# Turning 48 of the 64 output pieces by transposing DMA transfers in place of TensorE, in an eight-core transformer layer kernel

## What was changed

Pieces 0 to 47 are no longer turned by TensorE. SyncE issues transposing transfers that read bufA and write bf16 into free columns beside the buffers of x: four transfers of 128 x 256 for two pieces at a time in the first half (double buffered, two pairs), and four of 128 x 1024 for eight pieces at a time in the second. VectorE adds them from SBUF instead of PSUM. The x buffers of the first half go from four to two, so that SyncE now waits for the store of a piece to land before it loads the piece two later into the same buffer. The pieces of the first half are added in units 60 to 75 instead of 58 to 75, those of the second half from unit 123 on instead of 122. The last 16 pieces are still turned by TensorE, in the last unit two after each of four products.

```diff
--- before.py
+++ after.py
@@ -34,7 +34,7 @@
     "mt0", "mt1", "wal0", "wal1", "wal2", "wal3",
     "cbs", "cbl0", "cbl1", "cbl2", "cbl3", "isl", "qr0", "qr1", "ql", "ow0", "ow1", "wbl0", "wbl1",
     "wl0", "wl1", "wl2", "xp0", "xp1", "xp2", "xp3", "rp0", "rp1", "rp2", "rp3",
-    "xr0", "xr1", "rr0", "rr1", "rr2", "rr3", "gx0", "gx1", "gx2", "gx3", "qo0", "qo1", "qo2", "qo3",
+    "tr0", "tr1", "xr0", "xr1", "rr0", "rr1", "rr2", "rr3", "gx0", "gx1", "qo0", "qo1",
 ) + tuple(f"hx{i}" for i in range(16)) + tuple(f"ho{i}" for i in range(16)) + (
 
     "g_ident",
@@ -217,16 +217,14 @@
 
 def pieces_in(u):
 
-    if 58 <= u < 62:
-        return {4: u - 58}
-    if 62 <= u < 76:
-        return {1: 2 * u - 120, 4: 2 * u - 119}
-    if 122 <= u < 126:
-        return {j: 4 * u - 456 + n for n, j in enumerate((1, 2, 4, 5))}
+    if 60 <= u < 76:
+        return {1: [2 * u - 120], 4: [2 * u - 119]}
+    if 123 <= u < 126:
+        return {j: [4 * u - 460 + n] for n, j in enumerate((1, 2, 4, 5))}
     if u == 126:
-        return {j: 47 + j for j in range(1, 6)}
+        return {0: [44], 1: [45], 2: [46, 47], 4: [48], 5: [49]}
     if u == 127:
-        return {0: 53, 1: 54, 2: 55, 3: 56, 4: 57}
+        return {0: [50, 51], 1: [52, 53], 2: [54, 55], 3: [56, 57]}
     return {}
 
 
@@ -548,8 +546,22 @@
 
     def xo(n):
         if n < 32:
-            return strip((7, 13, 14, 15)[n % 4]).bitcast(F32)
+            return strip((7, 13)[n % 2]).bitcast(F32)
         return bufB[:, (n % 16) * D:(n % 16) * D + 1024].bitcast(F32)
+
+    def tb(n):
+
+        if n < 32:
+            return strip(14 + n // 2 % 2)[:, n % 2 * 512:n % 2 * 512 + 512]
+        c = n % 16 * D + 1024
+        return bufB[:, c:c + 512]
+
+    def tbs(n, j, num):
+
+        if n < 32:
+            return bass.AP(bufA, (14 + n // 2 % 2) * D + 1024 + j * 128,
+                           [[NT * D, 128], [512, num], [1, 128]])
+        return bass.AP(bufB, n % 16 * D + 1024 + j * 128, [[NT * D, 128], [D, num], [1, 128]])
 
     def last_piece(n):
 
@@ -649,7 +661,7 @@
             if i + 3 < NT:
                 park_x(i + 3)
             park_r(i)
-        for i, n in ((14, 0), (11, 1), (13, 2), (15, 3)):
+        for i, n in ((14, 0), (11, 1)):
             e.wait_ge(s[f"rp{i % 4}"], 16 * (i // 4 + 1))
             e.dma_start(out=two(xo(n)), in_=piece(d_x_t, n)).then_inc(s[f"gx{n}"], 16)
         e.wait_ge(s["p_p"], 7 * 56)
@@ -658,16 +670,34 @@
                 e.wait_ge(s[f"xp{ORD.index(m + 3) % 4}"], 64)
                 e.dma_start(out=bass.AP(bufB, m * D, [[NT * D, 128], [D, 4], [1, 1024]]),
                             in_=d_x1p[:, m:m + 4]).then_inc(s[f"xr{b}"], 16)
+        for j in range(4):
+            e.wait_ge(s[f"rp{j}"], 64)
+
+        def turn(n, num):
+
+
+            if n % 8 == 0 or n == 2:
+                e.wait_ge(s["v_rd"], reads_before(pair_end(n) + 1))
+            if 4 <= n < 32:
+                e.wait_ge(s["v_f"], n - 2)
+            p0, t = n % 32 // 8 * 2, n % 8
+            for j, m in enumerate((p0, p0 + 1, p0 + 8, p0 + 9)):
+                e.dma_start_transpose(out=tbs(n, j, num), in_=A(m, t * 128, (t + num) * 128)
+                                      ).then_inc(s["tr0" if n < 32 else "tr1"], 16)
+
+        turn(0, 2)
+        e.wait_ge(s["tr0"], 64)
+        turn(2, 2)
         for n in range(32):
             e.wait_ge(s["v_f"], n + 1)
-            e.dma_start(out=piece(d_out_t, n), in_=two(xo(n))).then_inc(s[f"qo{n % 4}"], 16)
-            if 2 <= n < 30:
-                e.wait_ge(s[f"qo{(n - 2) % 4}"], 16 * ((n - 2) // 4 + 1))
+            e.dma_start(out=piece(d_out_t, n), in_=two(xo(n))).then_inc(s[f"qo{n % 2}"], 16)
+            if n < 30:
+                e.wait_ge(s[f"qo{n % 2}"], 16 * (n // 2 + 1))
                 e.dma_start(out=two(xo(n + 2)), in_=piece(d_x_t, n + 2)).then_inc(
-                    s[f"gx{(n + 2) % 4}"], 16)
-            if n == 7:
-                for j in range(4):
-                    e.wait_ge(s[f"rp{j}"], 64)
+                    s[f"gx{n % 2}"], 16)
+            if n % 2 and n < 29:
+                e.wait_ge(s["tr0"], 32 * (n + 3))
+                turn(n + 3, 2)
             if n % 8 == 7:
                 for m in (n // 8 * 2, n // 8 * 2 + 8):
                     e.dma_start(out=bass.AP(bufA, m * D, [[NT * D, 128], [D, 2], [1, 1024]]),
@@ -675,6 +705,7 @@
         e.wait_ge(s["p_p"], 7 * 120)
         for n in range(16):
             e.dma_start(out=two(xo(32 + n)), in_=piece(d_x_t, 32 + n)).then_inc(s[f"hx{n}"], 16)
+        turn(32, 8)
         for n in range(32):
             e.wait_ge(s["v_f"], 33 + n)
             e.dma_start(out=piece(d_out_t, 32 + n), in_=two(xo(32 + n))).then_inc(
@@ -683,8 +714,10 @@
                 e.wait_ge(s[f"ho{n - 2}"], 16)
                 e.dma_start(out=two(xo(46 + n)), in_=piece(d_x_t, 46 + n)).then_inc(
                     s[f"hx{(n + 14) % 16}"], 16)
-        for i in range(4):
-            e.wait_ge(s[f"qo{i}"], 128)
+            if n == 3:
+                turn(40, 8)
+        for i in range(2):
+            e.wait_ge(s[f"qo{i}"], 256)
         for i in range(16):
             e.wait_ge(s[f"ho{i}"], 32)
 
@@ -1031,7 +1064,7 @@
                 tiles = [(m, n % 8) for m in (p0, p0 + 1, p0 + 8, p0 + 9)]
                 if n % 8 == 0:
                     e.wait_ge(s["v_rd"], reads_before(pair_end(n) + 1))
-            if 2 <= n < 62:
+            if 50 <= n < 62:
                 e.wait_ge(s["v_f"], n - 1)
             for j, (m, t) in enumerate(tiles):
                 i = e.matmul(turned(n)[:, j * 128:(j + 1) * 128], A(m, t * 128, t * 128 + 128),
@@ -1112,8 +1145,9 @@
                                  start=(k == 0 and j in (0, 1, 3)),
                                  stop=(k == 7), skip_group_check=(j not in (0, 1, 3)))
                 i.then_inc(s["p_p"], 1)
-                if j in turns:
-                    turn(turns[j])
+                for n in turns.get(j, ()):
+                    if n >= 48:
+                        turn(n)
         for n in range(61, 64):
             turn(n)
 
@@ -1377,12 +1411,18 @@
                                        ).then_inc(s["v_e"], 1)
 
         def finish(n):
-            e.wait_ge(s["p_f"], n + 1)
             if n < 32:
-                e.wait_ge(s[f"gx{n % 4}"], 16 * (n // 4 + 1))
+                e.wait_ge(s["tr0"], 64 * (n // 2 + 1))
+            elif n < 48:
+                e.wait_ge(s["tr1"], 64 * (n // 8 - 3))
+            else:
+                e.wait_ge(s["p_f"], n - 47)
+            if n < 32:
+                e.wait_ge(s[f"gx{n % 2}"], 16 * (n // 2 + 1))
             else:
                 e.wait_ge(s[f"hx{n % 16}"], 16 * (n // 16 - 1))
-            e.tensor_tensor(xo(n), turned(n), xo(n), ALU.add).then_inc(s["v_f"], 1)
+            e.tensor_tensor(xo(n), tb(n) if n < 48 else turned(n), xo(n), ALU.add
+                            ).then_inc(s["v_f"], 1)
 
         e.wait_ge(s["v_e"], 32)
         for u in range(NU):
@@ -1415,15 +1455,15 @@
                 out = buf(0)
                 e.wait_ge(s["a_cp"], 3 * n_up + 1)
                 read(1, out, 1, t1f)
-                if 1 in turns:
-                    finish(turns[1])
+                for n in turns.get(1, ()):
+                    finish(n)
                 for j in range(4):
                     wsum(u + 1, j)
                 out = buf(1)
                 e.wait_ge(s["a_cp"], 3 * n_up + 3)
                 read(4, out, 0, t5f)
-                if 4 in turns:
-                    finish(turns[4])
+                for n in turns.get(4, ()):
+                    finish(n)
                 out = buf(2)
                 e.wait_ge(s["a_cp"], 3 * n_up + 2)
                 read(5, out, 2, t2f)
@@ -1432,25 +1472,25 @@
                 e.wait_ge(s[f"rr{p // 2}"], 32)
             read(0, R_(0, 0, p), 0, R_(0, 0, p))
             wsum(u + 1, 0)
-            if 0 in turns:
-                finish(turns[0])
+            for n in turns.get(0, ()):
+                finish(n)
             e.wait_ge(s["v_rd"], n_rd + 1)
             read(1, R_(0, 0, p), 1, R_(0, 0, p))
             wsum(u + 1, 1)
-            if 1 in turns:
-                finish(turns[1])
+            for n in turns.get(1, ()):
+                finish(n)
             read(2, R_(0, 1, p), 0, R_(0, 1, p))
             wsum(u + 1, 2)
-            if 2 in turns:
-                finish(turns[2])
+            for n in turns.get(2, ()):
+                finish(n)
             read(3, R_(1, 1, p), 2, R_(1, 1, p))
             wsum(u + 1, 3)
-            if 3 in turns:
-                finish(turns[3])
+            for n in turns.get(3, ()):
+                finish(n)
             e.wait_ge(s["v_rd"], n_rd + 4)
             read(4, R_(1, 1, p), 0, R_(1, 1, p))
-            if 4 in turns:
-                finish(turns[4])
+            for n in turns.get(4, ()):
+                finish(n)
             if u == NU - 1:
                 finish(58)
             if 59 <= u < 63:
```

(4 more changed lines are left out.)

## The program it belongs to

```python
xn = layernorm(x)                                   # x: [8, 2048, 2048] f32
# attention block: layernorm, in_w, state-space heads, out_w, then the wide MLP
h = layernorm(xn, ln1_w, ln1_b) @ in_w + in_b
y = ssm_heads(h, A, Bm, Cm, Dm) @ out_w + out_b
r = xn + y
m = gelu(layernorm(r, ln2_w, ln2_b) @ w1 + b1) @ w2 + b2      # hidden size 8192
# expert block: top 2 of 8 experts of rank 128
e = sum_k combine[:, k] * (xn @ Wa[k] @ Wb[k])
out = x + (r + m) + e                               # [8, 2048, 2048] f32
```

## Where the time went without the edit

| | |
|---|---|
| measured times | 2470.96, 2522.24, 2637.0 us (median 2522.24) |
| profiled execution | 2472.33 us, span of its slowest core 2470.8 us |
| spans of the eight cores | 2462.5 to 2470.8 us |
| granted TensorE clock, mean of a core | 0.994 to 0.996 |
| busy share: TensorE, VectorE, ScalarE, GpSimd | 97%, 53%, 22%, 8% |
| DMA engines, hardware queue (SyncE) | 80.35 MB, 10.3% of 16 engines |
| DMA engines, software queue (GpSimd) | 162.59 MB, 38.9% of 16 engines |

### Its profile

One profiled execution on the slowest core, in us unless ns is written; L12 is line 12 of the kernel. 1 busy time (PEld: TensorE's weight loads), 2 busy tenths in 40 slices (PEclk: granted clock), 3 DMA queues, 4 the chain that ended last, 5 costly groups with the idle time before them and its releaser, 6 DMA issues.

```text
span 2470.8 us, 35238 instructions; the slowest of 8 cores (2462.5 to 2470.8 us)
## 1 busy us (share of the span) xinstructions
PE 2403.2 (97%) x12280; PEld 1121.0 (45%) x12280; DVE 1314.1 (53%) x2095; ACT 550.2 (22%) x783; POOL 198.5 (8%) x344
## 2 busy tenths in 40 slices
PE   5999999999998999999999999999999999999999
PEld 3544444444443444444444444444444444444444
DVE  6510044445566864555554554575665565555566
ACT  4511233321113323003103103202302301301300
POOL 0000000000000000010000000100001100000000
PEclk9999999999999999999999999999999999999999
DMA  9430132324221654455555444668874555554487
GB/s 240 121 58 7 27 58 59 61 60 111 34 43 35 141 123 86 86 87 90 88 92 88 86 86 86 143 137 186 199 155 86 87 87 91 90 89 87 86 177 216
DMA packets 118618, 245.19 MB, mean 99 GB/s; under 512 B 12841, under 2 KB 55849, under 8 KB 115890
## 3 DMA queue, kind: packets, MB, share of 16 engines
q0 software_dynamic: 61472, 162.59, 38.9%
q1 hardware_dynamic: 56978, 80.35, 10.3%
HBM read 376.07 MB, written 29.40 MB: 164 GB/s over the span
## 4 chain that ended last, share of the span: by engine, by line
PE 95%; DVE 2%; issue 1%; DMA 1%; ACT 1%; SPq 0%; DVEq 0%; ACTq 0%; POOLq 0%
PE pt_a L1110 49%; PE pt_b L1110 13%; PE pt_a L817 8%; PE pt_a L974 4%; PE pt_b L974 4%; PE pt_b L958 4%; PE pt_a L997 2%; PE pt_b L997 2%; PE pt_a L931 1%; DMA pool<-in_w_p 1%; PE pt_a L845 1%; PE pt_b L892 1%; PE pt_b L1037 1%; PE pt_a L933 1%; PE pt_b L785 1%
## 5 line engine op out<-in xcount | busy, mean ns | idle before, releaser
L1402 DVE TENSOR_TENSOR bufA<-pt_a,bufA 128x512 bf16<-128x512 f32 (+1 forms) x480 | 332.0, 692 | 441.6 <-PE pt_a L1110 438.5
L1110 PE MATMUL pt_a<-bufB,pool 128*128 128x512 bf16 x2248 | 507.2, 379 | 0.1
L1110 PE MATMUL pt_a<-pool 128*128 128x512 bf16 x1536 | 347.5, 379 | 0.0
L1110 PEld LDWEIGHTS pt_a<-bufB,pool 128*128 128x128 bf16 x2248 | 219.5, 98 | 262.8 <-issue 0.5
L1586 ACT ACTIVATE bufA<-pt_a 128x512 f32<-128x512 f32 x160 | 95.5, 597 | 819.2 <-PE pt_a L1110 819.2
L1110 PE MATMUL pt_a<-bufB,bufA 128*128 128x512 bf16 x1080 | 245.7, 379 | 0.0
L817 PE MATMUL pt_a<-bufA,pool 128*128 128x512 bf16 x1024 | 231.8, 388 | 2.8 <-DVE pool L1217 2.7
L1110 PEld LDWEIGHTS pt_a<-pool 128*128 128x128 bf16 x1536 | 149.6, 98 | 177.3 <-issue 0.4
L1589 ACT ACTIVATE pool<-bufA,b_c 128x512 bf16<-128x512 f32 x192 | 138.6, 722 | 310.8 <-DVE bufA L1402 310.8
L1402 DVE TENSOR_TENSOR bufA<-pt_b,bufA 128x512 bf16<-128x512 f32 (+1 forms) x160 | 110.7, 692 | 148.2 <-PE pt_b L1110 148.0
L1110 PE MATMUL pt_a<-pool,bufA 128*128 128x512 bf16 x768 | 173.6, 379 | 0.0
(11 more groups left out here) (194 smaller groups left out, 2292.8 us busy)
## 6 DMA issues: line engine op xcount, KB each, us to landing
pool<-w_p POOLq DMA_DIRECT2D x172, 512.0 KB, 7.0
bufA<-w_p POOLq DMA_DIRECT2D x84, 512.0 KB, 7.1
pool<-x SPq DMA_DIRECT2D x16, 1024.0 KB, 9.3
pool<-in_w_p POOLq DMA_DIRECT2D x16, 512.0 KB, 7.6
pool<-out_w_p POOLq DMA_DIRECT2D x16, 512.0 KB, 5.2
bufA<-x SPq DMA_DIRECT2D x32, 256.0 KB, 5.0
out<-bufA SPq DMA_DIRECT2D x32, 256.0 KB, 4.7
bufB<-x SPq DMA_DIRECT2D x32, 256.0 KB, 11.3
```

What stands on the lines that cost most here:

```text
L1110: i = e.matmul(bank(u, x), wblk(u, b)[:, k * 128:(k + 1) * 128], X_(name, k) if up else H_(name, k), start=(k == 0 and j in (0, 1, 3)), st ...
L1402: e.tensor_tensor(out, bank(u, x), other, ALU.add).then_inc(s["v_rd"], 1)
```

## Timing with the edit

New time over old: 1.0488, so slower.

The changed kernel is slower: the ratio to the kernel before is 1.0488, with a 95% interval of 1.0466 to 1.0511. It takes 2587 to 2599 us against 2470 to 2472 us. Both medians, 2607.94 us after and 2496.8 us before, contain executions in which one die ran at a lower clock; the ratios and the times given here leave those out.

What follows compares the result with a forecast made beforehand. TensorE was taken to bound the stretch, with SyncE's round longer than a unit after the change. From 2471 us: 23 added, 7 and 3.5 saved, 2 lost in the last unit, giving 2485 us, range 2458 to 2550.

Steps and rivals of the forecast that it cites:

- What bounds the stretch, and the saving: Stretch of the 48 pieces: TensorE bounds it; 0.22 us saved per piece, at most 10.6 us, 7.0 in the first half.
- Where the cost lies: First half, SyncE's queue: two stores landing, two loads and four transposing transfers take 13.0 us, longer than the 12.1 us unit.
- The round's size: SyncE, first half: 13.0 us added up, estimated as 14 us; over 15 rounds 15 x (14 - 12.1) = 28 us.
- the issue of a transposing transfer: SyncE's queue, first half: no row has its time; taken as no less than a load's 0.6 us, four per round.
- the store, put at its median landing: SyncE, first half: each store takes 4.7 us to land before the 0.6 us load, 2 x 5.3 us per round.
- The slack of 5 us: First half, buffers and VectorE: some 5 us of slack taken off the 28 us, leaving 23 us added.
- The second half: 16 x buffers loaded ahead, eight pieces have more than a unit to be turned: 3.5 us saved, 2 us lost.
- The last unit: End of the second half: VectorE has two pieces after each product; 2 us lost.
- The other way out: Whole kernel: the strongest way to the other side is slower; chance of slower 0.33.
- The prediction's slower case: SyncE's queue: transfer issue 1.5 us, round near 17 us, 73 us, late group before unit 123; about 2545 us.

## Afterwards

### Why the prediction was wrong

It forecast no change, 2485 us within 2458 to 2550 us. The kernel takes 2587 to 2599 us, 4.9% more than before, outside the range.

**The main cause.** In the first half the change put three waits in a row for each of only two x buffers: the store of a piece must land before x is loaded into its buffer, the load must land before the next piece is added, and SyncE stands still in the middle, with four transposing transfers ahead of the next store. SyncE's round for two pieces took 18.3 us instead of the 12.5 us of a unit, 90 us over 15.5 rounds, and SyncE never stood waiting for an add in it, so this round set the pace. The runs divide the loss. With the kernel before cut to two x buffers and its first pieces moved to units 60 to 75, the ratio was 1.0198, about 49 us. With the first half as changed and the second as before it was 1.0366, so the transposing transfers in the same queue added 42 us. The third part, 30 us, is the second half: ratio 1.0488 for the whole change against 1.0366. These parts are of the slowest core, which is the measured time; for the median core of the same executions they are 28, 60 and 15 us. Two runs show that the round is the cause and not the transfers as such. With the x loads and their waits moved to GpSimd's queue, TensorE's waits in the first half fell from 60 to 77 us to 23 to 31 us. With the first half's transposing transfers kept but the x reloads and SyncE's waits left out, the kernel took 2464 and 2466 us, some 6 us less than before, and no core's TensorE waited more than 0.5 us; that run lacks the 30 loads themselves too, so it does not part them from the waits.

**What bounds the stretch, and the saving: right.** The prediction had TensorE as the bound before the change, and at most 0.22 us to save for a piece, 7.0 us for the 32 of the first half. TensorE did run there without a gap, and with the transposing transfers kept and the reloads left out some 6 us appeared. In the changed kernel that gain is buried under the waits.

**Where the cost lies: right in kind.** The prediction named SyncE's round, two stores landing, two loads and four transfers, as longer than the unit.

**The round's size: mis-sized, and the step that failed.** It was put at 14 us and measured 18.3 us. One term was the issue of a transposing transfer, put at no less than the 0.6 us of a load; it took 1.2 us, 4.8 us for four instead of 2.4. The other was the store, put at its median landing of 4.7 us. In the old kernel the landing of a store ranged up to 8.8 us, and nothing waited for one until two pieces later. Now every store is waited for at once, and each round has one that runs beside a weight load: in three successive rounds that one took 7.1 to 9.4 us to land, the other 2.5 to 5.0 us. On the slowest core the mean landing was 5.9 us, 11.8 us for the two of a round instead of 9.4. A sum of landings goes by their mean, and with such late ones the mean lies above the median. The two terms make 4.8 us more than the 13.0 us that the prediction had added up; it allowed 1 us. The last 0.5 us of the round was not split up. For 15 rounds the forecast had 28 us; it was 90.

**The slack of 5 us: not there.** It was taken off for buffers and for VectorE, without a row that showed it. Two buffers alone already cost time: with two x buffers and TensorE turning every piece, the mean round was 15.2 us on the slowest core, where 2 x 5.3 = 10.6 us had been reckoned for stores and loads, and the kernel took 2513 to 2526 us. There one chain of a store and the load behind it took 8.14 + 9.32 us, and the landing of the load, which is part of the way from one use of a buffer to the next, was in no term of the prediction.

**The second half: wrong.** The forecast counted 3.5 us saved, because eight pieces had more than a unit to be turned, and 2 us lost in the last unit. A group of eight pieces had 16 to 18 us from its first issue until VectorE wanted it; from first issue to landing it took 22 to 23 us on two ordinary cores, and 34 and 38 us on the slowest. TensorE waited 12 to 39 us by core, before units 123 and 125. The transfers are not slow alone: behind the last store the same megabyte was turned in 7.4 us. Beside the weight loads they are: with the weight loads of the last two units left out, the second group of eight pieces issued in 5.4 to 5.9 us, by core, against 12.7 to 29.5 us for the same group in the changed kernel, and its add did not wait. The DMA share of 0.95 before the change was in view, and its effect on a deadline was not reckoned. The last unit, for whose two pieces after each product 2 us had been counted, lost next to nothing: behind the second group TensorE waited 0.7 us in all on the slowest core, ahead of its last turns, and it waited 0.7 us there in the kernel before too.

**The clock: left out.** A wait of TensorE costs more than its length. Core 3 after, three windows: inside a wait, the eight matmuls behind it, and the next eight (us, busy times, PEclk, DMA share, GB/s).

```profile
2497.50:2507.50 10.00, 0.00 (x0) 0.00 (x0) 0.00 (x0) 0.00 (x0) 0.00 (x0) 0.50 1.09 147
2509.17:2512.41 3.24, 3.24 (x9) 1.19 (x10) 2.26 (x4) 0.00 (x0) 0.00 (x0) 0.57 0.48 162
2512.41:2514.15 1.74, 1.74 (x10) 0.78 (x8) 1.29 (x2) 0.00 (x0) 0.00 (x0) 1.00 0.04 10
```

The granted clock is at its lower level, 0.50 or 1.2 GHz, while TensorE waits and for most of the first product behind the wait, which takes 3.24 us instead of 1.73, and is back at its upper level, 2.4 GHz, for the next. With 17 waits on a core, and if each costs what this one did, that is about 17 x 1.5 = 26 us, an estimate. TensorE's busy time says much the same: on core 2 it rose from 2400.5 to 2422.9 us although 48 x 0.22 = 10.6 us of turns had gone, 33 us in all. That core's span grew from 2467.7 to 2559.9 us, by 92 us; its waits for VectorE are 60.1 + 12.7 = 72.8 us and its busy time grew by 22.4 us, together 95 us. A third of what was lost, 33 of 106 us before the saved turns are taken off, is thus matmuls that ran longer, not waits.

**The other way out.** The prediction's slower case, 2545 us, had one of the two causes of the long round (a transfer that takes longer to issue and holds back the stores, put at 1.5 us and a round near 17 us) and a late group before unit 123. That its round comes near the measured one is partly luck: its issue time was too long and its stores too early. The outcome lay on that side and further out, since that case left out the late stores, the second late group and the clock.

The Trainium skill, Advanced Engine Details and Errata, section X-Bar Transpose (TRN2), says that on trn2 transposing transfers are as fast as regular ones. Alone, the trace bears that out within limits: 1 MB in 7.4 us is 142 GB/s with issue and landing, and the kernel's plain 1 MB loads of x at its start took 9.3 us to land (median), with other loads beside them; but each transposing transfer took 1.2 us to issue against 0.6 us for a load. Beside weight loads a group of that size took about three times as long as alone. So what holds for a transfer alone said nothing of this deadline: alone, a group would land well inside its 16 us.

### What to carry to other kernels

Before an extra buffer is given up, write the chain of one buffer from use to use (store landing, load issue, load landing, use) with the mean and the late landings of the trace, not their medians, and compare it with the time between two uses of that buffer. Do the same for the round of every engine that stands still inside the chain, with all else that this engine has to issue in a round. A transfer that has a deadline is to be costed by what else the DMA engines carry in that window, since four transfers of one size took 7 us alone and some 22 us beside weight loads. Work taken off the bounding engine is only worth its own time, here 0.22 us for a piece, while each wait put in its place also costs time at the lower clock.

### What the runs showed of the hardware that was not expected

A transposing transfer on SyncE's queue takes 1.17 to 1.36 us to issue when nothing else is in flight, a mean of about 1.2 us for 128 x 256 and 1.3 us for 128 x 1024, so the larger one costs the queue nearly four times less per byte; beside weight loads single issues of the larger one took up to 12.1 us, and SyncE stood in that issue. A store of 256 KB right behind four of the smaller ones was not late for that: on the slowest core eight such stores landed in 2.5 to 5.0 us when they were issued ahead of a weight load, while stores issued with one or up to 5 us behind it took 5.1 to 13.2 us. Cores differ much in such a stretch: in the same execution the wait for the second half's two groups cost TensorE 12 us on one core and 39 us on another. Why core 3 fared so much worse was not tried.
